# A recommendation tower on one core: rotated copies of the first layer's output by DMA instead of VectorE shuffles

## The chip, the cores and the metric

The kernel runs on one core of one Trainium2 chip. The metric is the device time in microseconds (us) of one execution; lower is better. Each kernel is run several times, and the median is told.

## The reference

1024 rows each have 32 categorical ids and 16 dense numbers. Each id picks a row of 64 numbers from its own table. Two layers then take products of pairs of fields, and a small dense network follows:

```python
e = stack([tbl_f[ids[:, f]] for f in range(32)], axis=1)          # 1024 x 32 x 64
def _cin_layer(h, h0, W, b):
    Wr = W.reshape(W.shape[0], h.shape[1], h0.shape[1])
    return relu(einsum('bhd,bmd,ohm->bod', h, h0, Wr) + b[None, :, None])
x1 = _cin_layer(e, e, W1, b1)                                    # 128 outputs
direct2 = _cin_layer(x1[:, :64], e, W2, b2)                      # 64 x 32 pairs
z = sum(concatenate([x1[:, 64:], direct2], axis=1), axis=-1)     # 1024 x 192
h = relu(concatenate([z, dense_ctx], axis=1) @ W_top1 + b_top1)
h = relu(h @ W_top2 + b_top2)
y = h @ W_top3
```

The first layer is symmetric in its pairs, so each unordered pair of fields is formed once and its two weights are added. Both layers are the work: for every row and each of the 64 places d, the products of all pairs, and a matmul over the pairs.

## The kernel before, in words

**Chunks.** 1024 rows are 8 tiles of 128 rows. A tile's 64 places d are cut into 16 pieces of four, so there are 128 chunks, each with 4 x 128 = 512 columns. In a chunk the partition axis holds fields or pairs of fields. The chunks of a loop are written out in pairs, an even and an odd one, since many buffers come in two (`parity`). The order on each engine is written out by hand; engines meet through semaphores, and each engine works through its own list in order.

**Preparation of a chunk.** GpSimd (POOL) gathers table rows into `land`, two or three fields per chunk for the next tile (L239). SP, the engine that issues plain DMAs, copies `land` to `emb` once per tile (L231). The values of two chunks ahead are split into three bf16 parts: ACT copies the high part (L427), DVE takes the rest (`split_rest`, L535), ACT the middle (L431), DVE the low part (`split_low`, L540). PE transposes the parts into `misc` (L293), ACT copies them to `stack` (L435). From `stack`, 0/1 matrices `sel` make on PE five arrangements of the 32 fields over the 128 partitions: four, y0 to y3, in `ybank` (`make_y`, L298), and one, b, in `misc` (`make_b`, L303), which ACT copies to `bsb` (`copy_b`, L439).

**First layer.** DVE multiplies the four y by `bsb` into `whole` (`product1` with j = 0 to 3, L546); PE applies W1 (`use_l1`, L309 and L316). One part of the pairs needs more care and is made once more as `raw16` (L555) and `p16` (L559). `product1` with j = 0 is `raw16` and then the first `whole`. ACT applies bias and relu and writes the 64 hidden outputs twice, one below the other, to `xr[:, parity, 0]` (`relu_x`, L460), so that they fill 128 partitions.

**Second layer.** 64 x 32 pairs are 16 tiles of 128: four y times four rotated copies of x, `xr[:, parity, a]` with a = 0 to 3. The copies 1 to 3 are made by DVE with `stream_shuffle` (L616), which rotates by a inside each group of 32 partitions. Five of the 16 products are kept in f32 (`whole`, L546): y2 and y3 with the unrotated copy, at the start of a chunk, and y0 with the copies 0, 1, 2 at its end. I call the last three the closing products. The other eleven go in two parts of reduced precision: DVE writes the product to `raw` (L567), ACT rounds it to `high` (L447), POOL subtracts to get `low` (L255), and PE takes three matmuls (L323, L324, L326). I call these eleven the splits 0 to 10; `SPLITS` names y and a of each. Split 0 is (1, 0), so it uses the unrotated copy; splits 1, 2, 3 need the copies 1, 2, 3.

**The list of DVE in a chunk** (`iteration`, L610): split 0; shuffle 1; y2 product; shuffle 2; split 1; y3 product; shuffle 3; splits 2 and 3; `raw16` and `whole` 0 of the next chunk; splits 4 to 6; `whole` 1; `rest` for two chunks ahead; splits 7 to 9; `p16`; `whole` 2 and 3; split 10; additions of sums to `z1` and `z2` (L575; one in an even chunk, two in an odd one); `split_low`; the three closing products. PE's list (L356) begins a chunk with `make_b` for the next one and y0, then split 10 of the chunk before, the products of y2 and y3, then splits 0 to 9 with y1 to y3 and the first layer's matmuls between them, the transposes (L293), and the closing products. `make_b` stands behind the closing products of the chunk before, and `raw16` waits for `copy_b`:

```python
def product1(dve, c, parity, before, j):
    if j == 0:
        dve.wait_ge(s_b, c + 1)
    dve.wait_ge(s_y, YS * c + j + 1)
```

The rings `raw`, `high` and `low` hold eleven tiles, so DVE may run one chunk ahead of POOL and PE. After the last chunk DVE sums over d (L660) and PE and ACT run the dense network (L415, L529).

Of the kernel before, what the change touches and what calls it, by code (L numbers as in the profile page):

```python
# [36 lines left out]
P = 128  # L37
FIELDS = 32
D = 64
# [12 lines left out]
BETA = (31, 30, 16, 13)  # L52
B16 = 2
# [13 lines left out]
GATHER_IN = PER_TILE - 3  # L67
EMB_TILES = 2
# [26 lines left out]
def dlrm_tower(nc, dense, ids, tables, W_top1, b_top1, W_top2, b_top2, W_top3,  # L95
               W1a, W1b, b1, W2, b2, identity, select, out):
    with ExitStack() as ctx:
# [3 lines left out]
        def sem(name):  # L101
            return ctx.enter_context(nc.semaphore(name))
# [54 lines left out]
        def ytile(j, parity):  # L157
            return ybank[:, YS if j == 0 and parity else j, :]
# [33 lines left out]
        s_shuf = sem("s_shuf")  # L192
# [13 lines left out]
        def _(sp):  # L206
# [19 lines left out]
            sp.wait_ge(s_gath, 16 * FIELDS * 2)  # L226
            sp.dma_start(emb[:, :, D:2 * D], land[:, :, :]).then_inc(s_rows, 16)
            with sp.Fori(EMB_TILES, TILES) as t:
                sp.wait_ge(s_gath, t * (16 * FIELDS) + 16 * FIELDS)
                sp.wait_ge(s_parts, t * PER_TILE - PER_TILE)  # L230
                sp.dma_start(emb[:, :, bass.ds(t % EMB_TILES * D, D)], land[:, :, :]).then_inc(s_rows, 16)  # L231
            sp.wait_ge(s_act, 2 * (MT1 + MT2 + 1))
# [345 lines left out]
        def _(dve):  # L578
# [31 lines left out]
            def iteration(c, parity, last1=False, last2=False, first=False):  # L610
# [4 lines left out]
                def shuffle(a):  # L615
                    nc.vector.stream_shuffle(xr[:, parity, a, :], xr[:, parity, 0, :],  # L616
                                             [(i + a) % FIELDS for i in range(FIELDS)]).then_inc(s_shuf, 1)

                for k, (j, a) in enumerate(SPLITS[:-1]):
                    if j == 1 and a:  # L620
                        dve.wait_ge(s_shuf, c * (XS - 1) + a)
                    make_split(dve, c, k, ytile(j, parity), xr[:, parity, a, :])
                    if k == 0:
                        shuffle(1)
                    if k < 2:
                        make_whole(dve, at, k, ytile(k + 2, parity), xr[:, parity, 0, :], wait=not first)
                        shuffle(k + 2)
                    if not last1 and k in LAST_OF:
                        product1(dve, c + 1, 1 - parity, at, LAST_OF.index(k) - 1)
                    if k == LAST_OF[2] and not last2:  # L630
                        split_rest(dve, c + 2)
# [32 lines left out]
            direct, other = slice(HID, P), slice(0, HID)  # L664
            for half in range(NB // HALF):
# [68 lines left out]
```

## Time and profile before

| | |
|---|---|
| median of 3 runs | 2612.32 us |
| lowest, highest | 2611.52, 2613.58 us |
| span of the profiled execution | 2610.4 us, first to last instruction |
| TensorE clock granted | 0.997 of 2.4 GHz |
| loop over chunks, within the span | about 60 to 2550 us |
| busy: PE, weight loads, DVE, ACT, POOL | 2358.5, 1312.0, 2529.2, 1548.9, 2167.8 us |

For the profiled execution the page gives its span alone; what an execution takes around its first and last instruction is seen from the median, 1.9 us above the span. A busy time is a union of an engine's spans, and a matmul's end is modelled, so PE's share is no measure of how close it is to its peak. Instructions of one engine overlap a little: a product on DVE has a span of 0.68 us, but the next one starts 0.60 us after it. So in a chain of work the distance from start to start counts, and the timeline gives it.

### The profile page before, as it was taken

Reading aid. Unit: us, or ns where it says so; the run is one execution under the profiler, and the core shown is the slowest. Engines: PE = TensorE matmul, PEld = TensorE weight load, DVE = VectorE, ACT = ScalarE, POOL = GpSimd, SP = SyncE. Lnnn points to the kernel's source line nnn. Section 1 sums busy time; section 2 is a strip of 40 time slices with the busy share of each in tenths; the row PEclk is TensorE's granted clock in tenths of the full one; section 3 lists DMA queues with packets and bytes.
Section 4 is the critical chain, followed back from the end, with each engine's and each line's share of the span. In section 5 each row is a group of like instructions: output and inputs, shape, how many; then the busy total and the mean of one; then the engine's idle time right before and its main releaser. Section 6 shows DMA issues by size and latency. Waiting matters only on the chain.

```text
span 2610.4 us, 38218 instructions
## 1 busy us (share of the span) xinstructions
PE 2358.5 (90%) x7880; PEld 1312.0 (50%) x7880; DVE 2529.2 (97%) x4057; ACT 1548.9 (59%) x2705; POOL 2167.8 (83%) x1676
## 2 busy tenths in 40 slices
PE   2999999999999999999999999999999999999998
PEld 0555555555555555555555555555555555555553
DVE  3999999999999999999999999999999999999996
ACT  1666666666666655655655665666666666666662
POOL 5988978988888987988888987888878888777772
PEclk9999999999999999999999999999999999999999
DMA  2000000000000000000000000000000000000000
GB/s 64 5 4 5 20 1 4 4 4 20 2 4 5 4 19 3 4 4 5 18 2 5 4 4 18 4 4 5 20 1 5 4 4 20 0 0 0 0 0 0
DMA packets 40292, 19.29 MB, mean 7 GB/s; under 512 B 34801, under 2 KB 35441, under 8 KB 40114
## 3 DMA queue, kind: packets, MB, share of 16 engines
q0 software_dynamic: 8192, 8.40, 1.7%
q1 hardware_dynamic: 32050, 10.45, 1.7%
q14 instruction: 47, 0.39, 0.0%
q8 instruction: 3, 0.05, 0.0%
HBM read 11.49 MB, written 0.00 MB: 4 GB/s over the span
## 4 chain that ended last, share of the span: by engine, by line
PE 46%; DVE 24%; issue 14%; POOL 11%; DVEq 2%; ACT 2%; POOLq 0%; DMA 0%; ACTq 0%
PE acc L309 20%; DVE raw L567 12%; POOL low L255 9%; DVE z L575 5%; PE acc L323 5%; PE acc L326 5%; PE acc L324 5%; PE misc L309 4%; DVE whole L546 4%; PE ybank L298 3%; ACT high L447 2%; PE ybank L415 1%; POOL emb L239 1%; DVE p L559 1%; PE misc L303 1%
## 5 line engine op out<-in xcount | busy, mean ns | idle before, releaser
L255 POOL TENSOR_TENSOR low<-raw,high 128x512 fp32r<-128x512 f32 x1408 | 1922.1, 1394 | 330.1 <-ACT high L447 314.8
L447 ACT CAST high<-raw 128x512 fp32r<-128x512 f32 x1408 | 851.8, 617 | 653.6 <-DVE raw L567 649.8
L567 DVE TENSOR_TENSOR raw<-ybank,xr 128x512 f32<-128x512 f32 x1408 | 900.9, 676 | 5.0 <-ACT xr L460 4.9
L323 PE MATMUL acc<-high,w2h 128*128 128x512 f32 x1408 | 793.4, 563 | 0.0
L309 PE MATMUL acc<-whole,w2t 128*128 128x512 f32 x1280 | 619.8, 606 | 12.1 <-DVE whole L546 11.0
L309 PE MATMUL misc<-whole,w1t 128*128 128x512 f32 x1024 | 530.5, 620 | 30.4 <-DVE whole L546 23.0
L326 PE MATMUL acc<-low,w2h 128*128 128x512 f32 x1408 | 554.5, 394 | 1.2 <-POOL low L255 1.2
L324 PE MATMUL acc<-high,w2l 128*128 128x512 f32 x1408 | 553.0, 393 | 0.0
L546 DVE TENSOR_TENSOR whole<-ybank,xr 128x512 f32<-128x512 f32 x640 | 412.1, 675 | 0.0
L546 DVE TENSOR_TENSOR whole<-ybank,bsb 128x512 f32<-128x512 f32 x512 | 340.7, 687 | 8.1
L309 PEld LDWEIGHTS acc<-whole,w2t 128*128 128x128 f32 x1280 | 227.4, 189 | 239.1 <-DVE whole L546 138.7
L323 PEld LDWEIGHTS acc<-high,w2h 128*128 128x128 f32 x1408 | 265.7, 189 | 130.2 <-issue 92.9
L324 PEld LDWEIGHTS acc<-high,w2l 128*128 128x128 f32 x1408 | 267.3, 190 | 120.4 <-issue 92.8
L298 PE MATMUL ybank<-stack_raw,sel 96*128 96x512 bf16 x512 | 198.8, 390 | 119.2 <-DVE raw L567 119.0
L326 PEld LDWEIGHTS acc<-low,w2h 128*128 128x128 f32 x1408 | 264.2, 188 | 65.6 <-POOL low L255 3.3
L616 DVE STREAM_SHUFFLE xr<-xr 128x512 f32<-128x512 f32 x384 | 279.9, 729 | 0.0
L309 PEld LDWEIGHTS misc<-whole,w1t 128*128 128x128 f32 x1024 | 173.8, 189 | 195.3 <-DVE whole L546 156.2
L239 POOL DMA_INDIRECT land<-in_tbl,idxs x224 | 213.4, 953 | 54.4 <-issue 50.0
L575 DVE TENSOR_TENSOR z<-z,d 128x512 f32 (+1 forms) x192 | 247.7, 1316 | 0.8 <-ACT d L474 0.8
L298 PEld LDWEIGHTS ybank<-stack_raw,sel 96*128 96x128 bf16 x512 | 49.7, 97 | 365.8 <-DVE raw L567 321.9
L460 ACT ACTIVATE xr<-misc,bias 64x512 f32<-64x512 f32 x256 | 174.8, 683 | 36.6 <-PE misc L309 33.4
L540 DVE TENSOR_TENSOR parts<-rest,parts 128x128 bf16<-128x128 f32 x128 | 173.2, 1353 | 0.7 <-ACT parts L431 0.7
(49 smaller groups left out, 1243.7 us busy)
## 6 DMA issues: line engine op xcount, KB each, us to landing
emb<-land SPq DMA_DIRECT2D x7, 1024.0 KB, 5.4
land<-in_tbl,idxs POOLq DMA_INDIRECT x224, 2.4
w2t<-in_W SPq DMA_DIRECT2D x1, 1024.0 KB, 6.5
emb<-in_tbl,idxs POOLq DMA_INDIRECT x32, 2.5
wt<-in_W_top SPq DMA_DIRECT2D x1, 512.0 KB, 6.9
w1t<-in_W1a SPq DMA_DIRECT2D x1, 320.0 KB, 3.5
whole<-in_W1b SPq DMA_DIRECT2D x1, 256.0 KB, 4.1
wt<-in_W_top SPq DMA_DIRECT2D x1, 256.0 KB, 7.0
```

Source lines behind the costliest of these rows:

```text
L239: nc.gpsimd.indirect_dma_start(to[:, f, 0:D], None, tables[f], bass.IndirectOffsetOnAxis(idxs[:, f:f + 1].bitcast(U32), 0)).then_inc(s_gat ...
L255: nc.gpsimd.tensor_tensor(low[:, i % PART_RING, :], raw[:, i % RAW_RING, :], high[:, i % PART_RING, :].bitcast(F32), ALU.subtract)\
L298: nc.tensor.matmul(ytile(j, parity), sel[:, j, :], stack[:, parity, :], start=True, stop=True).then_inc(s_y, 1)
L309: nc.tensor.matmul(psum, weights, whole[:, (k - L1_AT) % WHOLE_RING, :], start=start, stop=stop)\
L323: nc.tensor.matmul(psum, w2h[:, k, :], high[:, slot, :], start=False, stop=False)
L324: nc.tensor.matmul(psum, w2l[:, k, :], high[:, slot, :], start=False, stop=False)
L326: nc.tensor.matmul(psum, w2h[:, k, :], low[:, slot, :], start=False, stop=last)\
L447: nc.scalar.copy(high[:, i % PART_RING, :], raw[:, i % RAW_RING, :]).then_inc(s_high, 1)
L546: nc.vector.tensor_tensor(whole[:, (k - L1_AT) % WHOLE_RING, :], y, x, ALU.mult).then_inc(s_whole, 1)
L567: nc.vector.tensor_tensor(raw[:, k % RAW_RING, :], y, x, ALU.mult).then_inc(s_raw, 1)
L575: nc.vector.tensor_tensor(here, here, d[:, :], ALU.add).then_inc(done, 1)
L616: nc.vector.stream_shuffle(xr[:, parity, a, :], xr[:, parity, 0, :], [(i + a) % FIELDS for i in range(FIELDS)]).then_inc(s_shuf, 1)
```

## The change

The rotated copies of x are no longer made by DVE. SP, once both relu activations of a chunk are done, issues six DMAs inside SBUF: for each a = 1, 2, 3 one that moves rows a x 16 and up to the front, and one for the rows that wrap around. They rotate by 16 a over all 128 partitions (the 64 hidden outputs stand there twice). The arrangements y0 to y3 and b are laid out anew, group by group of 16 partitions (`Y_TURN`, `B_TURN`), so that all pairs still occur once; `select` and the weights follow. In DVE's list the two f32 products with the unrotated copy and then `product1(0)` of the next chunk, which is `raw16` and `whole` 0, come right after split 0; then DVE waits for all six DMAs, and splits 1 to 6 follow without anything between. The rest of the list stays. SP's copy of `land` to `emb` now stands between the rotations of the chunks 13 and 14 of a tile. Ahead of the final sums DVE waits once for its own `whole` products.

```diff
-            sp.wait_ge(s_gath, 16 * FIELDS * 2)
-            sp.dma_start(emb[:, :, D:2 * D], land[:, :, :]).then_inc(s_rows, 16)
-            with sp.Fori(EMB_TILES, TILES) as t:
+            def rotate(c, parity):
+                sp.wait_ge(s_x, 2 * c + 2)
+                for a in range(1, XS):
+                    turn = a * TURN
+                    sp.dma_start(xr[0:P - turn, parity, a, :], xr[turn:P, parity, 0, :]).then_inc(s_rot, 16)
+                    sp.dma_start(xr[P - turn:P, parity, a, :], xr[0:turn, parity, 0, :]).then_inc(s_rot, 16)
+
+            def next_tile(t):
                 sp.wait_ge(s_gath, t * (16 * FIELDS) + 16 * FIELDS)
-                sp.wait_ge(s_parts, t * PER_TILE - PER_TILE)
+                if not (isinstance(t, int) and t < EMB_TILES):
+                    sp.wait_ge(s_parts, t * PER_TILE - PER_TILE)
                 sp.dma_start(emb[:, :, bass.ds(t % EMB_TILES * D, D)], land[:, :, :]).then_inc(s_rows, 16)
+
+            for c in range(PER_TILE):
+                rotate(c, c % 2)
+                if c == ROWS_AT:
+                    next_tile(1)
...
                 for k, (j, a) in enumerate(SPLITS[:-1]):
-                    if j == 1 and a:
-                        dve.wait_ge(s_shuf, c * (XS - 1) + a)
                     make_split(dve, c, k, ytile(j, parity), xr[:, parity, a, :])
                     if k == 0:
-                        shuffle(1)
-                    if k < 2:
-                        make_whole(dve, at, k, ytile(k + 2, parity), xr[:, parity, 0, :], wait=not first)
-                        shuffle(k + 2)
-                    if not last1 and k in LAST_OF:
+                        for w in range(2):
+                            make_whole(dve, at, w, ytile(w + 2, parity), xr[:, parity, 0, :], wait=not first)
+                        if not last1:
+                            product1(dve, c + 1, 1 - parity, at, 0)
+                        dve.wait_ge(s_rot, (c + 1) * (16 * 2 * (XS - 1)))
+                    if not last1 and k in LAST_OF[2:]:
                         product1(dve, c + 1, 1 - parity, at, LAST_OF.index(k) - 1)
```

DVE's list, from the first split of chunk 1 on (the loop repeats it). `raw<-ybank,xr` is a split, `whole<-ybank,xr` a product with x, `stack_raw<-ybank,bsb` is `raw16`, `whole<-ybank,bsb` a product of the first layer. Before:

```order
L567 TENSOR_TENSOR raw<-ybank,xr 128x512
L616 STREAM_SHUFFLE xr<-xr 128x512
L546 TENSOR_TENSOR whole<-ybank,xr 128x512
L616 STREAM_SHUFFLE xr<-xr 128x512
L567 TENSOR_TENSOR raw<-ybank,xr 128x512
L546 TENSOR_TENSOR whole<-ybank,xr 128x512
L616 STREAM_SHUFFLE xr<-xr 128x512
L567 TENSOR_TENSOR raw<-ybank,xr 128x512 x2
L555 TENSOR_TENSOR stack_raw<-ybank,bsb 32x512
L546 TENSOR_TENSOR whole<-ybank,bsb 128x512
L567 TENSOR_TENSOR raw<-ybank,xr 128x512 x3
L546 TENSOR_TENSOR whole<-ybank,bsb 128x512
```

After, the same stretch (the lines of the changed file stand 24 further down):

```order
L591 TENSOR_TENSOR raw<-ybank,xr 128x512
L570 TENSOR_TENSOR whole<-ybank,xr 128x512 x2
L579 TENSOR_TENSOR stack_raw<-ybank,bsb 32x512
L570 TENSOR_TENSOR whole<-ybank,bsb 128x512
L591 TENSOR_TENSOR raw<-ybank,xr 128x512 x6
L570 TENSOR_TENSOR whole<-ybank,bsb 128x512
L559 TENSOR_TENSOR rest<-emb,parts 128x128
```

The three shuffles are gone, `raw16` has moved from behind three rotated splits to a place ahead of all of them, and the splits 1 to 6 stand in one run.

SP's list, behind the loads of the start. Before, it is one copy per tile, in a loop:

```order
L230 ISA
L231 ISA
L231 DMA emb<-land 128x32x64
L228 REGISTER_ALU
L228 COMPARE_AND_BRANCH
L233 DMA out<-land 1x1024
```

After, here around chunk 13 of the first tile:

```order
L236 DMA xr<-xr 112x512
L237 DMA xr<-xr 16x512
L236 DMA xr<-xr 96x512
L237 DMA xr<-xr 32x512
L236 DMA xr<-xr 80x512
L237 DMA xr<-xr 48x512
L243 DMA emb<-land 128x32x64
L236 DMA xr<-xr 112x512
```

Six DMAs per chunk stand on SP now, and the copy to `emb` is behind those of chunk 13. PE, ACT and POOL keep their lists.

## Rows read from the trace of the kernel before

**Rows 1.** The page: busy time of each engine; the group of the shuffles.

```profile
PE 2358.5 (90%) x7880; PEld 1312.0 (50%) x7880; DVE 2529.2 (97%) x4057; ACT 1548.9 (59%) x2705; POOL 2167.8 (83%) x1676
...
L616 DVE STREAM_SHUFFLE xr<-xr 128x512 f32<-128x512 f32 x384 | 279.9, 729 | 0.0
```

**Rows 2.** Windows, first to last `raw16` in a chunk: busy us (count), clock, DMA share.

```profile
65.10:2537.70 2472.60, 2283.38 (x7690) 1276.91 (x7689) 2456.73 (x3968) 1512.22 (x2646) 2108.28 (x1616) 1.00 0.03 6
```

**Rows 3.** Timeline of DVE, two chunks: start us, us, engine, line, op, tiles.

```profile
1313.91 0.68 DVE L567 TENSOR_TENSOR raw<-ybank,xr 128x512 f32<-128x512 f32 x1
...
1316.37 0.67 DVE L567 TENSOR_TENSOR raw<-ybank,xr 128x512 f32<-128x512 f32 x1
...
1319.49 0.68 DVE L555 TENSOR_TENSOR stack_raw<-ybank,bsb 32x512 f32<-32x512 f32 x1
1320.21 0.69 DVE L546 TENSOR_TENSOR whole<-ybank,bsb 128x512 f32<-128x512 f32 x1
1320.81 1.88 DVE L567 TENSOR_TENSOR raw<-ybank,xr 128x512 f32<-128x512 f32 x3
...
1323.21 0.62 DVE L535 TENSOR_TENSOR rest<-emb,parts 128x128 f32<-128x128 bf16 x1
...
1332.71 0.68 DVE L567 TENSOR_TENSOR raw<-ybank,xr 128x512 f32<-128x512 f32 x1
...
1339.61 1.88 DVE L567 TENSOR_TENSOR raw<-ybank,xr 128x512 f32<-128x512 f32 x3
...
1351.38 1.87 DVE L546 TENSOR_TENSOR whole<-ybank,xr 128x512 f32<-128x512 f32 x3
1353.18 0.68 DVE L567 TENSOR_TENSOR raw<-ybank,xr 128x512 f32<-128x512 f32 x1
```

**Rows 4.** Timeline of POOL in the same two chunks.

```profile
1317.92 1.28 POOL L255 TENSOR_TENSOR low<-raw,high 128x512 fp32r<-128x512 f32 x1 [1.16 <-ACT high L447]
1319.75 12.41 POOL L255 TENSOR_TENSOR low<-raw,high 128x512 fp32r<-128x512 f32 x9 [0.54 <-ACT high L447]
...
1338.54 12.78 POOL L255 TENSOR_TENSOR low<-raw,high 128x512 fp32r<-128x512 f32 x9 [0.55 <-ACT high L447]
```

**Rows 5.** Timeline of ACT in the same two chunks and the start of the next.

```profile
1315.94 0.59 ACT L439 COPY bsb<-misc 128x512 f32<-128x512 f32 x1 [0.63 <-PE misc L303]
1317.15 0.62 ACT L447 CAST high<-raw 128x512 fp32r<-128x512 f32 x1 [0.62 <-DVE raw L567]
...
1329.55 1.39 ACT L460 ACTIVATE xr<-misc,bias 64x512 f32<-64x512 f32 x2 [0.23 <-PE misc L309]
...
1335.37 0.59 ACT L439 COPY bsb<-misc 128x512 f32<-128x512 f32 x1 [1.25 <-PE misc L303]
...
1355.22 0.59 ACT L439 COPY bsb<-misc 128x512 f32<-128x512 f32 x1 [0.64 <-PE misc L303]
```

**Rows 6.** Timeline of PE at the turn of the short chunk.

```profile
1331.87 0.39 PE L326 MATMUL acc<-low,w2h 128*128 128x512 f32 x1
...
1334.95 0.38 PE L303 MATMUL misc<-stack_raw,sel 96*128 96x512 bf16 x1
```

**Rows 7.** One line at a time: count, then ns least/median/most, first and last start.

```profile
L575 DVE TENSOR_TENSOR z<-z,d x192: 683/1103/1783, 91.0 to 2575.0; 128x512 f32 x186, 128x512 f32<-128x512 f32 x6
...
L540 DVE TENSOR_TENSOR parts<-rest,parts x128: 291/1373/1384, 46.5 to 2529.1; 128x128 bf16<-128x128 f32 x128
...
L535 DVE TENSOR_TENSOR rest<-emb,parts x128: 356/621/920, 45.8 to 2521.0; 128x128 f32<-128x128 bf16 x124, 128x128 f32<-128x128 f32 x4
```

**Rows 8.** Timeline of SP at the start: issues of DMAs.

```profile
3.76 0.43 SPq L213 DMA_DIRECT2D bias<-in_L_rec_b  x1
...
5.34 1.08 SPq L218 DMA_DIRECT2D wt<-in_W_top  x1
```

**Rows 9.** DMA issues: count, KB, median us to landing.

```profile
emb<-land SPq DMA_DIRECT2D x7, 1024.0 KB, 5.4
...
idx<-in_ids SPq DMA_DIRECT2D x1, 128.0 KB, 2.3
```

More of the change, by code:

```diff
@@ L51 @@
 YS, XS = 4, 4
-BETA = (31, 30, 16, 13)
-B16 = 2
+TURN = 16
+Y_TURN = (((0, 7), (0, 6), (1, 5), (1, 15)), ((1, 8), (0, 12), (0, 15), (1, 3)),
[3 rows of a table added]
+B_TURN = ((0, 6), (1, 3), (0, 15), (1, 0), (0, 12), (1, 13), (0, 0), (1, 14))
+B16 = 1
 SPLITS = ((1, 0), (1, 1), (1, 2), (1, 3), (2, 1), (2, 2), (2, 3), (3, 1), (3, 2), (3, 3), (0, 3))
@@ L67 @@
 GATHER_IN = PER_TILE - 3
+ROWS_AT = GATHER_IN
 EMB_TILES = 2
@@ L191, in dlrm_tower @@
         s_x = sem("s_x")
-        s_shuf = sem("s_shuf")
+        s_rot = sem("s_rot")
         s_d1 = sem("s_d1")
@@ L664, in _ @@
             direct, other = slice(HID, P), slice(0, HID)
+            dve.wait_ge(s_whole, whole_before(CHUNKS - 1))
             for half in range(NB // HALF):
@@ L685, with turned @@
     from concourse.bass_utils import run_bass_kernel_spmd
-    select = np.zeros((PARTS * FIELDS, YS + 1, 4, FIELDS), np.float32)
-    for j in range(YS + 1):
-        for q in range(4):
-            turn = BETA[q] if j == YS else 4 * j + 16 * (q // 2)
-            for i in range(FIELDS):
-                select[(i + turn) % FIELDS::FIELDS, j, q, i] = 1.0
-    def pair_rows(q, i, j, a):
-        y = (i + 4 * j + 16 * (q // 2)) % FIELDS
-        return (32 * (q % 2) + (i + a) % FIELDS, y)
-    q, i = (v.reshape(-1) for v in np.meshgrid(np.arange(4), np.arange(FIELDS), indexing="ij"))
+    group, lane = np.divmod(np.arange(P), TURN)
+    def turned(turns):
+        half, turn = np.array(turns)[group].T
+        return TURN * half + (lane + turn) % TURN
+    ys = [turned([of[j] for of in Y_TURN]) for j in range(YS)]
+    bs = turned(B_TURN)
+    select = np.zeros((PARTS * FIELDS, YS + 1, P), np.float32)
+    for j, fields in enumerate([*ys, bs]):
+        for part in range(PARTS):
+            select[part * FIELDS + fields, j, np.arange(P)] = 1.0
     w1 = np.asarray(inputs["L0_rec_W1"]).reshape(CIN, FIELDS, FIELDS)
@@ L705 @@
     for j in range(YS):
-        y, b = (i + 4 * j + 16 * (q // 2)) % FIELDS, (i + np.array(BETA)[q]) % FIELDS
-        w1a[:, j], w1b[:, j] = w1[:, y, b].T, w1[:, b, y].T
-    w1b[B16 * FIELDS:(B16 + 1) * FIELDS, 0] = 0
-    first = np.arange(FIELDS)
+        w1a[:, j] = w1[:, ys[j], bs].T
+        w1b[:, j] = np.where((ys[j] == bs)[:, None], 0, w1[:, bs, ys[j]].T)
     for part in (1, 2, 3):
-        w1a[part * FIELDS:(part + 1) * FIELDS, YS] = w1[:, first, (first + 16) % FIELDS].T
-    w2p = np.stack([w2[(slice(None), *pair_rows(q, i, j, a))].T for j in range(YS) for a in range(XS)], axis=1)
+        w1a[part * FIELDS:(part + 1) * FIELDS, YS] = w1[:, ys[0][0:FIELDS], bs[B16 * FIELDS:(B16 + 1) * FIELDS]].T
+    w2p = np.stack([w2[:, (np.arange(P) + TURN * a) % HID, ys[j]].T for j in range(YS) for a in range(XS)], axis=1)
     arrays = {f"tbl_{f}": np.ascontiguousarray(inputs[f"tbl_{f}"]) for f in range(FIELDS)}
```

10 lines of the change are left out of this document (7 added, 3 removed), and 3 rows, old and new, of the table Y_TURN.

## Prediction

> **What bounds the kernel now.** I read the page first. VectorE (DVE) is busy 97% of the span, GpSimd (POOL) 83%, TensorE (PE) 90%, and 384 shuffles stand among DVE's groups [rows 1]. The windows view says the same of the loop alone: between the first `raw16` product (at 65.1 us) that is made inside a chunk and the last one (2537.7 us) lie 126 chunks and 2472.6 us, 19.62 us each, with DVE busy 2456.7 us of them [rows 2]. DVE's timeline then shows one short chunk (even; one addition to `z1`/`z2`), 1313.91 to 1332.71, 18.80 us, and one long chunk (odd; two additions), to 1353.18, 20.47 us [rows 3]. The pair takes 39.27 us, and DVE waits nowhere in it. So DVE's own list of work is the bound, and the three shuffles per chunk are on it. POOL, in contrast, waits before its first products and then subtracts nine `low` tiles without a gap, 12.41 us in the short chunk and 12.78 us in the long one [rows 4]; PE and ACT have their waits too.
>
> **What goes.** From the first split of a chunk to `raw16` DVE now needs 5.58 us (1313.91 to 1319.49) [rows 3]: six products and three shuffles. A product follows the one before it after 0.60 us (1320.21 to 1320.81), the first after 0.61, so the shuffles take 5.58 - 3.6 = about 1.9 us of the path, not 3 x 0.729, since they overlap their neighbours. If nothing else changed, a pair would take 39.27 - 3.8 = 35.5 us.
>
> **What comes: a loop through `bsb`.** The product `raw16` of the next chunk (L555) needs the copy `bsb` (L439). The copy needs the matmul L303, which PE issues only after the three `acc<-whole` products that close the chunk before. In the short chunk shown, that copy ended at 1315.94 + 0.59 = 1316.53, or 2.62 us after the chunk's first split; in the long one at 1335.96, or 3.25 us after it [rows 3, 5]. Now `raw16` comes 5.58 us in and never meets the copy. After the change it is fourth, 1.8 us in, and behind it in DVE's order stand every rotated split and so all but one of POOL's tiles. That closes a loop that did not exist: copy `bsb`, `raw16`, split 1, its `high`, nine `low` tiles, PE's split 9, the transposes, the closing products, L303, copy `bsb`. Its length, for a short chunk:
> - copy to `raw16`: 0.10, the delay from a product's end (1316.37 + 0.67) to its `high` (1317.15) [rows 3, 5];
> - `raw16` and the first `bsb` product: 1.32 (1319.49 to 1320.81) [rows 3];
> - split 1 to its `low`: 1.55 (1316.37 to 1317.92) [rows 3, 4];
> - nine `low` tiles: 12.41. The run shown is tiles 2 to 10; after the change it is tiles 1 to 9, but DVE's `rest`, `p16`, one addition to z and `parts` fall into it, as they do now [rows 4];
> - the last `low` to PE's L326: 0.05, an estimate below the 0.10 above; L326 to L303, with transposes and closing products: 3.08 (1331.87 to 1334.95) [rows 6];
> - L303 to the end of the copy: 1.01 (1334.95 to 1335.96) [rows 5, 6].
>
> Sum: 19.52 us. In a long chunk the same way with 12.78 gives 19.89 us. There another path is longer. From split 4 to the closing products DVE takes 11.77 us now (1339.61 to 1351.38), and that list is unchanged; splits 1 to 3 go ahead of it, 1.80 us. From the first closing product to the end of the copy it is 4.43 us (1351.38 to 1355.22 + 0.59) [rows 3, 5]. With 0.10 and 1.32 this is 19.42 us, plus what `rest` (L535) loses.
>
> **What `rest` loses.** L535, L540 and L575 read both operands from SBUF, and their times spread: 356 to 920 ns, 291 to 1384, 683 to 1783 [rows 7]. The least are from stretches where POOL did nothing; the rest waited for POOL's tile of 1.28 us (the row of 1317.92) [rows 4]. Today `rest` starts at 1323.21, late in a tile, and takes 0.62. After the change it stands 6 splits and a product after split 1, 4.2 us, and the tiles of POOL start 1.55 us after split 1 and then every 1.24 us (my estimate from 1.28 with its small overlap): `rest` is asked for 0.2 us after the start of the third and waits about 1.0 us, then runs 0.36. It ends 0.7 us later than it does now, with 0.05 more for the next such instruction, `p16` (an estimate). So the long path is 19.42 + 0.75 = 20.17 us. The bounds of this term are 0 (it hits a gap) and 1.0. The Trainium skill, "SBUF — State Buffer", on the ports that VectorE and GpSimd share, says that a VectorE instruction with two SBUF inputs and a GpSimd instruction exclude each other for the whole instruction and the loser blocks. By that rule the wait is the full remainder of the tile, as I take it; by today's row alone (0.62) the long chunk would be the 19.89 us of POOL's way. The trace agrees with the rule as far as the spread of L540, 291 to 1384 ns, goes. A short chunk has 1.67 us less on DVE's way, 18.5, so its 19.52 stands.
>
> **The six DMAs.** They start when both `xr` activations are done. Now that is at 1329.55 + 1.39 = 1330.94, or 10.13 us after split 4 (1320.81) [rows 3, 5]; after the change it is 1.80 + 10.13 + 0.75 = 12.7 us after split 1. The next split 1 comes at least 19.5 us after this one, so the six have 6.8 us, 7.2 on average. SP issues a DMA in 0.43 us, worst 1.08 [rows 8]; a copy of 1024 KB inside SBUF lands 5.4 us after its issue, one of 128 KB from HBM after 2.3 [rows 9]. The six move 768 KB. Issue of five and landing of the last: 5 x 0.47 + 2.5 = 4.9 us; lower bound 2.3 + 5 x 0.43 = 4.5, upper 5 x 1.08 + 2.5 = 7.9. I take 4.9, since the rows of SP are mostly near 0.43. So they are hidden by 2 us, and DVE's wait for `bsb` is that cover: at 35.5 us a pair (17.8 a chunk) they would be 5.1 us and only just hidden. SP also issues the 1024 KB copy to `emb` in chunk 13 of a tile, behind that chunk's six; it has most of a chunk to land, so it costs nothing. POOL's gathers share the 16 DMA engines, busy 3% of the loop [rows 2]; nothing.
>
> **Field layout, `select`, weights.** They change values and partitions, not counts or shapes: nothing. The added wait for `s_whole` at the end is for long done work: nothing. At the start split 1 of chunk 0 waits for the first rotation, yet `raw16` comes 2.2 us earlier; at the end three more splits follow `raw16`, about 1.9 us more. Together about nothing.
>
> **Sum.** A pair takes 19.52 + 20.17 = 39.69 us against 39.27, +0.42; 63 pairs give +26 us on the span of 2610.4, so 2637. The median of the runs, 2612.3, lies 1.9 us above that span; I add the same and forecast **2639 us**, 1.0% slower. DVE's 3.8 us per pair are given back as a wait for `bsb`. The forecast's own range: with no loss at `rest` the pair is 39.41, +9 us; with 0.3 us per chunk of error either way in the chain (seven terms, several read from one place) it is +-38. That is 2590 to 2680.
>
> **Rivals.**
> - A: the loop does not bind, since `bsb` is there in time or DVE runs ahead. Then DVE or POOL bounds. POOL's 11 tiles (12.41 x 11/9 = 15.2) and 2.5 gathers of about 1.25 us in 13 of 16 chunks come to 18.3 us, and a chunk cannot be shorter there: 2612 - 1.3 x 126 = 2448. For it: DVE's list is 97% of today's time. Against it: the copy ends 2.6 to 3.3 us in, after the 1.8 at which it will be wanted. Chance 0.10.
> - B: the loop binds, but POOL's nine tiles run as its isolated ones do, 1.28 each: 11.5 us, because the DVE instructions fall otherwise. The loop is then 18.6 us in short chunks and, without a wait in `rest`, at most 19.4 in long ones, and less where z waits less too: 2490 to 2540. Against it: every one of these DVE instructions still has to run between split 1 and the closing products, while POOL is never idle. Chance 0.10.
> - C, slower by another mechanism: the rotated copies are late. It decides above 7.2 us from activation to landing. If each issue takes the 1.08 us of the worst row and DVE's wait moves to `s_rot`: 6 x 1.08 + 2.5 = 9.0 us, 1.8 x 126 = +227, 2839. Chance 0.08.
> - D: the six do not overlap, each takes the 2.3 us of a small transfer: 13.8 us, 6.6 over, +832, about 3440. The Trainium skill, "DMA: Bandwidth & Descriptors", rules for kernel authors, advises against two transfers to disjoint parts of the partitions, as they serialize over the same engines. The rows of SP speak against a full serialization: issues follow at half a microsecond, and 1024 KB land in 5.4. Chance 0.02.
>
> **Chances and range.** The forecast's mechanism has 0.70: 0.10 of it below no change, 0.08 within 0.2% (what can be told from no change here, about 5 us), 0.52 above. With A and B faster is 0.30, same 0.08, and with C and D slower is 0.62. The range reaches from B, 2490, to 2700; it leaves out A, C and D.
>
> **What would show it.** Right: DVE idle about 1.9 us per chunk before `raw16`, released by ACT's `bsb`; no wait of DVE for a DMA; the nine `low` tiles still 12.4 to 12.8 us; L535 near 1.3 us; a period of 19.5 and 20.2 in turn. Wrong: DVE still over 95% busy (A), `low` tiles at 1.29 throughout (B), or DVE released by xr's DMAs before split 1 (C, D).

## Result and profile after

The changed kernel takes 2641.8 us (median of 4 runs, 2640.4 to 2642.7) against 2612.2 us for the kernel before on the same chip. The ratio is 1.0111, with a 95% interval of 1.0097 to 1.0126: 1.1% slower, 3 us above the forecast. The profiled execution has a span of 2640.8 us (2610.4 before) at a granted clock of 0.997.

The page after, three groups of it. The first line is the busy time of each engine; in the others stand the group, its count, busy us and mean ns, then the idle time just before and its releaser.
```profile
PE 2353.4 (89%) x7880; PEld 1323.1 (50%) x7880; DVE 2373.9 (90%) x3289; ACT 1512.9 (57%) x2705; POOL 2163.3 (82%) x1676
...
L579 DVE TENSOR_TENSOR stack_raw<-ybank,bsb 32x512 f32<-32x512 f32 x128 | 87.5, 683 | 184.9 <-ACT bsb L463 184.9
...
L559 DVE TENSOR_TENSOR rest<-emb,parts 128x128 f32<-128x128 bf16 (+1 forms) x128 | 165.2, 1290 | 30.5 <-ACT parts L507 30.5
```
DVE was busy 97% in [rows 1] and is at 90% now. The 279.9 us of shuffles have gone, DVE's busy time fell by only 155.3 us, because the shuffles had overlapped their neighbours and `rest` grew from 0.62 to 1.3 us. In exchange 184.9 us of waiting for `bsb` have come, 1.44 us for each of 128 (1.9 forecast). DVE waits for the rotation only in the first and the last chunk (1.0 and 5.0 us); this is the table of waits after (us in total, times, longest):
```profile
DVE stack_raw L579 <- ACT bsb L463: 184.9, 128, 3.2
PEld acc L350 <- POOL low L279: 170.2, 261, 1.1
```
The windows view after, from the first to the last `raw16` inside a chunk, as in [rows 2]:
```profile
62.95:2562.45 2499.50, 2275.50 (x7686) 1286.77 (x7685) 2305.73 (x3213) 1476.84 (x2645) 2104.35 (x1617) 1.00 0.15 46
```
126 chunks now take 2499.5 us, 19.84 each against 19.62: +26.9 us. The remaining +3.5 us lie outside. The first `raw16` comes 2.2 us earlier (62.95 against 65.10), and from the last one to the end of the span it is 78.4 us instead of 72.7. The DMA share rose from 0.03 to 0.15.

DVE's timeline after, over a long and a short chunk (start us, us, engine, line, op, tiles, in brackets idle before and releaser), answers to [rows 3]:
```profile
1313.31 3.67 DVE L591 TENSOR_TENSOR raw<-ybank,xr 128x512 f32<-128x512 f32 x6
...
1317.49 1.32 DVE L559 TENSOR_TENSOR rest<-emb,parts 128x128 f32<-128x128 bf16 x1
...
1327.58 1.87 DVE L570 TENSOR_TENSOR whole<-ybank,xr 128x512 f32<-128x512 f32 x3
...
1332.14 0.68 DVE L579 TENSOR_TENSOR stack_raw<-ybank,bsb 32x512 f32<-32x512 f32 x1 [0.91 <-ACT bsb L463]
1332.86 0.69 DVE L570 TENSOR_TENSOR whole<-ybank,bsb 128x512 f32<-128x512 f32 x1
1333.47 3.67 DVE L591 TENSOR_TENSOR raw<-ybank,xr 128x512 f32<-128x512 f32 x6
...
1351.66 0.69 DVE L579 TENSOR_TENSOR stack_raw<-ybank,bsb 32x512 f32<-32x512 f32 x1 [1.94 <-ACT bsb L463]
```
POOL, PE and ACT in the same stretch, answering to [rows 4], [rows 6] and [rows 5]:
```profile
1314.87 13.92 POOL L279 TENSOR_TENSOR low<-raw,high 128x512 fp32r<-128x512 f32 x10 [3.81 <-ACT high L471]
...
1335.03 13.49 POOL L279 TENSOR_TENSOR low<-raw,high 128x512 fp32r<-128x512 f32 x10 [2.81 <-ACT high L471]
```
```profile
1327.56 0.50 PE L350 MATMUL acc<-low,w2h 128*128 128x512 f32 x1 [0.55 <-POOL low L279]
...
1330.99 0.38 PE L327 MATMUL misc<-stack_raw,sel 96*128 96x512 bf16 x1
...
1347.34 0.50 PE L350 MATMUL acc<-low,w2h 128*128 128x512 f32 x1
...
1350.53 0.38 PE L327 MATMUL misc<-stack_raw,sel 96*128 96x512 bf16 x1
```
```profile
1331.40 0.59 ACT L463 COPY bsb<-misc 128x512 f32<-128x512 f32 x1 [0.63 <-PE misc L327]
...
1344.70 1.39 ACT L484 ACTIVATE xr<-misc,bias 64x512 f32<-64x512 f32 x2 [0.23 <-PE misc L333]
...
1350.95 0.59 ACT L463 COPY bsb<-misc 128x512 f32<-128x512 f32 x1 [1.62 <-PE misc L327]
```
The loop of the short chunk can be read off step by step. `raw16` starts at 1332.14, split 1 at 1333.47 (1.33), its `low` at 1335.03 (1.56). PE's product with the ninth `low` tile is at 1347.34, 12.31 later (12.25 for the nine tiles and 0.06 behind them), and L327 at 1350.53 (3.19). The copy ends at 1351.54 (1.01), and the next `raw16` starts at 1351.66 (0.12). Together 19.52 us. In the long chunk DVE's own list sets the end: the closing products come at 1327.58, the copy ends at 1331.99 (4.41 later), `raw16` follows at 1332.14. The chain of the shown long chunk is 1.33 + 14.27 + 4.41 + 0.15 = 20.16 us. This repeats: over all 126 chunks the periods of `raw16` alternate, 19.52 and 20.15 us in the mean.

### The profile page after: what moved, and what is told of

Same layout as the page of the kernel before. It is cut to its first block, busy times and chain, and to the rows that moved or that the text cites. A ratio compares the mean times of both kernels' runs of the same rounds, so it can differ in the third digit from the quotient of the medians.

```text
span 2640.8 us, 38061 instructions
## 1 busy us (share of the span) xinstructions
PE 2353.4 (89%) x7880; PEld 1323.1 (50%) x7880; DVE 2373.9 (90%) x3289; ACT 1512.9 (57%) x2705; POOL 2163.3 (82%) x1676
## 2 busy tenths in 40 slices
DMA packets 101734, 120.02 MB, mean 45 GB/s; under 512 B 47089, under 2 KB 47729, under 8 KB 101554
## 4 chain that ended last, share of the span: by engine, by line
issue 26%; DVE 21%; POOL 20%; PE 18%; ACT 6%; SPq 3%; DMA 3%; DVEq 2%; POOLq 0%; ACTq 0%
POOL low L279 18%; DVE raw L591 16%; PE acc L333 9%; DVE whole L570 3%; DMA xr<-xr 3%; PE misc L333 2%; ACT high L471 2%; PE acc L350 2%; ACT bsb L463 2%; SPq L236 2%; ACT xr L484 1%; DVEq L590 1%; PE ybank L439 1%; DVE rest L559 1%; SPq L237 1%
## 5 line engine op out<-in xcount | busy, mean ns | idle before, releaser
L471 ACT CAST high<-raw 128x512 fp32r<-128x512 f32 x1408 | 826.2, 617 | 660.2 <-DVE raw L591 654.5
L591 DVE TENSOR_TENSOR raw<-ybank,xr 128x512 f32<-128x512 f32 x1408 | 881.7, 677 | 11.4 <-DMA xr<-xr 6.1
L350 PE MATMUL acc<-low,w2h 128*128 128x512 f32 x1408 | 583.0, 414 | 59.2 <-POOL low L279 43.6
L333 PE MATMUL acc<-whole,w2t 128*128 128x512 f32 x1280 | 602.9, 601 | 1.4
L333 PE MATMUL misc<-whole,w1t 128*128 128x512 f32 x1024 | 517.7, 608 | 0.6 <-DVE whole L570 0.6
L570 DVE TENSOR_TENSOR whole<-ybank,xr 128x512 f32<-128x512 f32 x640 | 402.4, 674 | 0.0
L333 PEld LDWEIGHTS acc<-whole,w2t 128*128 128x128 f32 x1280 | 232.5, 189 | 206.2 <-issue 135.3
L579 DVE TENSOR_TENSOR stack_raw<-ybank,bsb 32x512 f32<-32x512 f32 x128 | 87.5, 683 | 184.9 <-ACT bsb L463 184.9
L333 PEld LDWEIGHTS misc<-whole,w1t 128*128 128x128 f32 x1024 | 183.9, 189 | 116.6 <-DVE whole L570 73.0
L559 DVE TENSOR_TENSOR rest<-emb,parts 128x128 f32<-128x128 bf16 (+1 forms) x128 | 165.2, 1290 | 30.5 <-ACT parts L507 30.5
```

The lines of the kernel that those rows point to most:

```text
L333: nc.tensor.matmul(psum, weights, whole[:, (k - L1_AT) % WHOLE_RING, :], start=start, stop=stop)\
L350: nc.tensor.matmul(psum, w2h[:, k, :], low[:, slot, :], start=False, stop=last)\
L471: nc.scalar.copy(high[:, i % PART_RING, :], raw[:, i % RAW_RING, :]).then_inc(s_high, 1)
L570: nc.vector.tensor_tensor(whole[:, (k - L1_AT) % WHOLE_RING, :], y, x, ALU.mult).then_inc(s_whole, 1)
L591: nc.vector.tensor_tensor(raw[:, k % RAW_RING, :], y, x, ALU.mult).then_inc(s_raw, 1)
```

## Experiments

Each ran beside the kernel before, whose medians were 2612 to 2613.4 us. The last column has the mean short and the mean long period of `raw16`, over 63 of each; in the kernel before they are 18.74 and 20.51 us, in the change 19.52 and 20.15. The granted clock was 0.997 to 0.999 but for e10 (0.982), e11 (0.968), e12 (0.979) and e13 (0.965).

| label | edit | median us | ratio, 95% interval | short / long period, us |
|---|---|---|---|---|
| e1_no_rotation | no rotation | 2635.2 | 1.0084, 1.0068 to 1.0101 | 19.50 / 20.15 |
| e2_product_back | `raw16` late again | 2628.4 | 1.0057, 1.0040 to 1.0074 | 19.75 / 19.68 |
| e3_rest_later | `rest` one split later | 2641.7 | 1.0106, 1.0089 to 1.0123 | 19.51 / 20.15 |
| e4_b_early | L327 two closing products earlier | 2518.5 | 0.9635, 0.9619 to 0.9651 | 17.81 / 19.93 |
| e5_b_early_late | L327 one closing product earlier | 2535.1 | 0.9703, 0.9689 to 0.9718 | 18.66 / 19.34 |
| e7_before_b_early | e4's edit in the kernel before | 2612.7 | 1.0001, 0.9991 to 1.0010 | 18.74 / 20.50 |
| e8_sums_moved | z additions before `raw16` | 2548.9 | 0.9759, 0.9742 to 0.9775 | 19.11 / 19.10 |
| e9_b_early_sums_moved | e4 and e8 | 2459.0 | 0.9415, 0.9400 to 0.9431 | 18.40 / 18.37 |
| e10_product_back_three | e2, a semaphore per copy | 2585.9 | 0.9906, 0.9882 to 0.9930 | 18.34 / 20.48 |
| e11_three_b_early_sums | e9, a semaphore per copy | 2589.8 | 0.9918, 0.9904 to 0.9931 | 17.39 / 21.44 |
| e12_product_back_three_sums | e10 and e8 | 2563.9 | 0.9817, 0.9800 to 0.9834 | 18.09 / 20.36 |
| e13_order_alone | before, with the new order alone | 2719.2 | 1.0410, 1.0394 to 1.0426 | 19.72 / 21.19 |

### Is it the DMAs or the loop?

**e1_no_rotation.** The copies are not made, and the splits and closing products read the unrotated one; SP's copy to `emb` stands in a loop again, as in the kernel before. This kernel leaves the rotation out, so its output is not that of the reference.
```diff
-                    sp.dma_start(xr[0:P - turn, parity, a, :], xr[turn:P, parity, 0, :]).then_inc(s_rot, 16)
-                    sp.dma_start(xr[P - turn:P, parity, a, :], xr[0:turn, parity, 0, :]).then_inc(s_rot, 16)
...
-                        dve.wait_ge(s_rot, (c + 1) * (16 * 2 * (XS - 1)))
```


> The six DMAs per chunk and DVE's wait for them are taken out; the splits and the closing products read the unrotated copy of x in place of the rotated ones, so this kernel leaves the rotation out of the computation. Order of the products as in the change. Theory 1 (the loop through bsb sets the pace, the DMAs are hidden): 2639 to 2645 us, as the change, chunks of 19.5 and 20.2 us, and DVE idle 1.5 us per chunk before raw16. Theory 2 (the transfers cost the time, by their lateness or by disturbing others): back to 2610 us or below, down to 2400 if DVE's list is all that is left.

The periods stay as they were, within 0.02 us, and so does the wait:
```profile
DVE stack_raw L561 <- ACT bsb L445: 184.4, 128, 3.2
```
In the loop the six DMAs cost next to nothing, although they add 101 MB of traffic (the pages give 120.02 MB with them and 19.29 without): its 126 chunks take 2498.0 us here and 2499.5 with them. The medians differ by 6.6 us and the two profiled spans by 8.5, of which 7 lie at the two ends. From the last chunk's first product to the end of the span it is 59.2 us here and 64.9 with the rotation, and at the start split 1 of chunk 0 no longer waits for it.

**e2_product_back.** The three rotated copies still come by DMA, but `raw16` is back behind split 3.
```diff
-                        if not last1:
-                            product1(dve, c + 1, 1 - parity, at, 0)
                         dve.wait_ge(s_rot, (c + 1) * (16 * 2 * (XS - 1)))
-                    if not last1 and k in LAST_OF[2:]:
+                    if not last1 and k in LAST_OF:
```


> The rotation by DMA stays, but raw16 and the first bsb product go back behind split 3, as before. Theory 1: DVE no longer waits for bsb. Instead the rotation is in a loop of its own: split 1 to the end of the xr activations 1.8 + 1.32 + 10.13 + 0.75 = 14.0 us, then 5.6 us to the landing (65.39 - 59.80 in chunk 0 of the change), so 19.65 us per chunk, DVE released by the DMAs before split 1; about 2620 us. Theory 2 (the transfers only disturb): as the change, 2642, with no wait for a DMA. Theory 3 (raw16 ahead of the splits is the whole loss, the DMAs are far from late): 2450 to 2500 us.

The mean period is 19.72 us (19.65 expected); there is no wait for `bsb` any more, and another one has its place:
```profile
DVE raw L591 <- DMA xr<-xr: 184.1, 128, 4.7
```
Without the loop through `bsb` a second one binds, through the rotation: activation of `xr`, the six DMAs (split 1 starts 5.9 us after the activation in the mean, 5.6 at least), split 1, and what follows until the next activation ends (13.85 us; together 19.72). It is only 0.12 us per chunk shorter than the first. That is why putting the product back gains only 13 us over the change and leaves the kernel slower than before.

**e13_order_alone.** The shuffles of the kernel before, with the two `whole` products and `raw16` put right behind the first split, as in the change.
```diff
                     if k == 0:
                         shuffle(1)
+                        for w in range(2):
+                            make_whole(dve, at, w, ytile(w + 2, parity), xr[:, parity, 0, :], wait=not first)
+                            shuffle(w + 2)
+                        if not last1:
+                            product1(dve, c + 1, 1 - parity, at, 0)
-                    if k < 2:
-                        make_whole(dve, at, k, ytile(k + 2, parity), xr[:, parity, 0, :], wait=not first)
-                        shuffle(k + 2)
-                    if not last1 and k in LAST_OF:
+                    if not last1 and k in LAST_OF[2:]:
```


> The other half of the change alone: the kernel before, with its shuffles, but with both products with the unrotated copy and then raw16 and the first bsb product ahead of split 1. With the shuffles ahead of it raw16 comes 3.7 us after the first split, later than the copy bsb at 2.6 to 3.3 us, so that loop should not bind, while DVE's list of 18.80 and 20.47 us grows by what rest waits for POOL in its new place, 0.7 us: 19.5 and 21.2 us, about 2700 us, rest at 1.3 us. Rival (the order costs nothing as long as bsb is not waited for): 2613.

2719 us, 107 above the kernel before. Taken in this order, the change is the sum of two large steps: the order costs 107 us, and replacing the shuffles by DMAs in that order gives back 77 (2719 to 2642). Taken the other way round, by e2, the DMAs in the old order cost 16 us and the new order then 13; the two parts do not simply add. `rest` takes 1.3 us here too, which is 0.7 us of each chunk. Another part is PE's clock, which plays no part in the change itself (0.997 there): in 51 of the 63 short periods PE ran for a while at 1.2 GHz, and these take 19.79 us, the other 12 19.42. `bsb` is then late for the next `raw16`, in long chunks alone (its copy ends 3.98 us after the first split, where `raw16` could start at 3.81):
```profile
DVE stack_raw L555 <- ACT bsb L439: 21.9, 53, 2.8
```
So about 19 of the 107 us are the clock's, by 51 x 0.37 and by these waits (all but 2.8 us at the start).

### Moving the copy

**e4_b_early.** PE makes `b` and the first y behind the first closing product instead of behind the third, so two of the three closing products leave the loop through `bsb`; the transposes and the first closing product stay in it. ACT copies `b` ahead of the next chunk's first `high` and not behind it.
```diff
+                        if a == 1 and not last2:
+                            pe.wait_ge(s_whole, at + (L1_AT + YS + E_WHOLE))
+                            make_b(pe, c + 2, parity)
+                            make_y(0, parity)
...
-                if not last:
-                    make_b(pe, c + 1, 1 - parity)
-                    make_y(0, 1 - parity)
...
-                    if i == 0 and not last1:
-                        copy_b(act, c + 1, 1 - parity)
...
                     copy_stack(act, c + 2, parity)
+                    copy_b(act, c + 2, parity)
```


> The change with make_b and y0 of two chunks ahead issued on PE behind the first closing product in place of behind the third, and copy_b on ACT ahead of the next chunk's first high. Theory 1 (the loop copy, raw16, splits, nine low tiles, closing products, L303 sets the pace): 1.76 us of PE leave the loop in short chunks; long chunks meet DVE's own list, about 19.3 us; short ones fall to 17.8 to 18.5, where the rotation's loop of 12.7 + 5.6 = 18.3 us is next. Mean 18.6 to 18.9: 2480 to 2525 us. Theory 2 (the transfers are the cause): 2642, unchanged.

2518.5 us, 123 below the change and 95 below the kernel before beside it. PE in e4 behind a short chunk (a closing product is two matmuls of L333):
```profile
1286.92 0.49 PE L350 MATMUL acc<-low,w2h 128*128 128x512 f32 x1 [0.17 <-POOL low L279]
...
1287.50 1.08 PE L333 MATMUL acc<-whole,w2t 128*128 128x512 f32 x2
1288.42 0.38 PE L327 MATMUL misc<-stack_raw,sel 96*128 96x512 bf16 x1
```
From the ninth `low` product to L327 it is 1.50 us, where the change has 3.19, and the short period is 1.71 us less. Waits of e4 that remain on DVE, of `bsb` and of the rotation:
```profile
DVE stack_raw L582 <- ACT bsb L466: 20.4, 65, 2.8
...
DVE raw L594 <- DMA xr<-xr: 39.4, 65, 4.3
```
184.9 us of waiting for `bsb` have become 20.4, and DVE is busy 95% of the span. Each wait now comes in one chunk of two: the loop through `bsb` still just sets the short period, while the long one is set by DVE's own list and the rotation.

**e5_b_early_late.** The same with `a == 2`: one closing product later.

> As e4_b_early, but make_b and y0 stand behind the second closing product in place of the first, so half of the PE work leaves the loop: 0.88 us less per chunk than the change, 18.64 and 19.3 us, 2530 us. If e4 gained by anything else than the length of the loop (say by ACT's order), this one is at 2518 too.

18.66 and 19.34 us: the periods are 0.86 and 0.82 us below those of the change, about the time of one closing product (two matmuls 0.43 us apart). e4, two products, took 1.71 us off the short period. ACT's order is that of e4 in both, so the difference between them is the place of L327. That each step of one product moves the short period by its own time is what an instruction in the loop does.

**e7_before_b_early.** The control: e4's edit in the kernel before.

> The kernel before with the PE and ACT edit of e4_b_early alone (make_b and y0 behind the first closing product, copy_b ahead of the first high). Theory 1: before the change nobody waits for bsb, which is there 2.3 us before raw16 wants it, so nothing moves: 2610 to 2616 us. Rival (the edit of e4 is good by itself, by what it does for PE or ACT): 2520 to 2580 us.

2612.7 us, ratio 1.0001. The copy is ready 1.15 and 1.55 us after a chunk's first split instead of 2.62 and 3.25, and `raw16` still comes 5.57 us after it. So the early `b` is worth nothing in itself; it is worth 123 us where `raw16` waits for it.

### What lengthens the loop

**e3_rest_later.** `rest` one split later, where by the prediction's grid of tiles it would ask late in one.
```diff
-                    if k == LAST_OF[2] and not last2:
+                    if k == LAST_OF[2] + 1 and not last2:
                         split_rest(dve, c + 2)
```


> The change with split_rest behind split 7 in place of split 6, 0.6 us later against POOL's tiles. Theory 1 (in long chunks DVE's way through rest sets the loop, and rest waits for the rest of a tile): rest takes 0.7 us in place of 1.32, long chunks fall from 20.17 to 19.89 us (POOL's way), short ones stay at 19.52; 0.28 x 63 = 18 us less, 2624. Rival (rest is off the path, or its time is its own): 2642, rest at 1.32.

A miss: 2641.7 us, where 2624 was expected. Source lines of e3, `rest` and `p16` (count, ns least/median/most):
```profile
L559 DVE TENSOR_TENSOR rest<-emb,parts x128: 358/717/732, 45.9 to 2547.5; 128x128 f32<-128x128 bf16 x124, 128x128 f32<-128x128 f32 x4
...
L583 DVE TENSOR_TENSOR p<-stack_raw,p x128: 686/1707/1723, 51.8 to 2568.8; 32x512 fp32r<-32x512 f32 x128
```
`rest` lost its 0.6 us as expected (1315 to 717 ns), but `p16` behind it went from 1098 ns to 1707, and the periods moved by 0.01 us at most. The wait is not a property of one instruction: all that read two SBUF operands wait for the same train of POOL tiles. In the long chunk the last of them, `parts`, gets in with the end of the ninth tile wherever the others stood (in the change it ends at 1327.65, the tile at 1327.51), and the short chunk's length is that of the nine tiles itself.

**e8_sums_moved.** The additions to z stand in the gap where DVE waits for `bsb` and POOL is idle.
```diff
-                if not last1:
-                    add_sums()
...
+                        if parity and not last1:
+                            add_z(dve, c, z1, d1, s_d1, s_z1, c // 2)
+                        if not (isinstance(c, int) and c < 2):
+                            add_z(dve, c - 2, z2, d2, s_d2, s_z2, c - 2)
```
(`add_z` of z2 is thus a chunk later; chunks 2 and 3 are written out.)

> The change with the additions to z1 and z2 behind the two products with the unrotated copy, ahead of raw16, where DVE waits for bsb (z1 of the same chunk, z2 of two chunks before). Theory 1, with the part that VectorE's two-operand instructions and POOL's tiles hold each other up: the nine low tiles lose one stretched tile, 12.25 to 11.8 us, and DVE's way in long chunks is off the path, so both chunks take about 19.05 us; 2540 us. Rival (in long chunks only DVE's own amount of work counts): short chunks stay at 19.52, long ones fall to 19.5; 2600 us.

2548.9 us. Source lines of e8, z and `parts`:
```profile
L599 DVE TENSOR_TENSOR z<-z,d x192: 678/682/999, 78.8 to 2511.1; 128x512 f32 x183, 128x512 f32<-128x512 f32 x9
...
L564 DVE TENSOR_TENSOR parts<-rest,parts x128: 292/698/706, 47.3 to 2462.2; 128x128 bf16<-128x128 f32 x128
```
An addition takes 682 ns instead of 1102, `parts` 698 instead of 1368, and POOL's nine tiles take 11.80 us instead of 12.25 and 12.64. Long and short chunks are alike, 19.11 and 19.10 us, as they must be once the second addition is off the path. `rest` itself still takes 1314 ns. DVE still waits 281.7 us for `bsb`, so the loop through it still binds, shorter by what POOL's tiles lost.

**e9_b_early_sums_moved.** Both edits.

> Both e4_b_early and e8_sums_moved. The loop through bsb is 17.3 to 17.8 us, DVE's list about 17.2 and 18.4 us in short and long chunks, POOL's tiles and gathers 18.2, the rotation's loop 12.7 + 5.6 = 18.3 us. So 18.3 to 18.5 us per chunk, 2450 to 2475 us, with DVE waiting for the DMAs. If the additions cost nothing beyond their own place (no holding up), it stays near 2518.

2459.0 us, 5.9% below the kernel before and 6.9% below the change: the fastest of all. The mean period is 18.39 us. What is left of waiting on DVE is the rotation before all, and `bsb`:
```profile
DVE raw L594 <- DMA xr<-xr: 115.9, 127, 3.1
...
DVE stack_raw L582 <- ACT bsb L466: 65.7, 128, 2.8
```
The rotation's loop has this length: split 1 starts 5.77 us after the activation and the next activation ends 12.62 us after split 1, together 18.39. It is not POOL's work that sets it: POOL is idle for 0.9 us even of the periods with three gathers, and in the last tile, which has none, the period is still 18.24 us, with POOL idle for 3.9 us of it.

### A semaphore for each rotated copy

Three experiments let splits 1, 2 and 3 wait for their own copy alone (the part on SP, with a semaphore for each copy, is left out here).
```diff
...
+                    if j == 1 and a:
+                        dve.wait_ge(s_rot[a - 1], (c + 1) * 32)
                     make_split(dve, c, k, ytile(j, parity), xr[:, parity, a, :])
```


> e2_product_back with one semaphore for each rotated copy, so that split 1 waits for two DMAs, split 2 for the next two and split 3 for the last. If the wait for the six DMAs sets the pace of e2 (19.7 us), the loop for split 1 falls to 14.0 + 3 = 17 us, for split 3 to about 18.4, and DVE's list is the bound, 17.6 and 19.9 us: 2500 to 2530 us. If not, 2628.

> e10_product_back_three with the additions to z1 and z2 moved as in e8. In e10 long chunks took 20.7 us in the mean, with rest at up to 3.3 us. Without the additions behind split 10 DVE's list is 17.2 and 18.4 us; the rotation's loop for split 3 is 18.4: 2450 to 2480 us if rest waits once at most, above 2500 us if it waits 3.3 us in most long chunks.

> e9_b_early_sums_moved with one semaphore for each rotated copy. In e9 DVE waits 0.9 us per chunk for the six DMAs. Splits 1 and 2 can now start before the last two have landed, so that the rotation's loop falls below 18 us; then POOL's tiles and gathers (18.2 us in chunks with 2.5 gathers) and DVE's list are next: 17.9 to 18.2 us per chunk, 2405 to 2440 us. If rest meets POOL as badly as in e10 (waits of up to 3.3 us), 2460 or more.

Neither branch of e10 came true. e11 fell into its second one, 2460 or more, but by far more than the 3.3 us named there, and of e12 the second branch came true. Every short period became shorter than in the kernel that each was made from (e2's 19.75 to 18.34; e9's 18.40 to 17.39), so the wait for the rotation does give time back. The long periods became much longer: 20.48 and 21.44 us. DVE in e10, then POOL in e10, at one such place:
```profile
1370.81 3.32 DVE L559 TENSOR_TENSOR rest<-emb,parts 128x128 f32<-128x128 bf16 x1
```
```profile
1365.27 8.69 POOL L279 TENSOR_TENSOR low<-raw,high 128x512 fp32r<-128x512 f32 x7
...
1375.60 1.28 POOL L279 TENSOR_TENSOR low<-raw,high 128x512 fp32r<-128x512 f32 x1 [1.64 <-ACT high L471]
```
`rest` is asked for at 1370.81 and ends at 1374.13, after POOL has finished three more tiles of an unbroken run of seven (to 1373.96). In e11 it is worse. Source line of `rest` in e11:
```profile
L562 DVE TENSOR_TENSOR rest<-emb,parts x128: 358/1329/5880, 46.3 to 2496.8; 128x128 f32<-128x128 bf16 x122, 128x128 f32<-128x128 f32 x6
```
It takes 5.8 us in 42 chunks, and about 3.3 us in 37 of e10 and 40 of e12. The traces show what ends these waits. In all 119 chunks `rest` gets in only when POOL has worked off every tile that DVE has made and stands idle (1.6 to 2.0 us each time, as in the second row of POOL above): DVE, blocked, makes no more. They show where it happens, too. All 119 are long chunks in which POOL went from three gathers into its tiles without a pause, 2.4 to 2.8 us after split 1 instead of 1.56; of the other chunks only six (four of e10, two of e12) were like that, and in these `rest` asked later in a tile, 0.74 to 0.79 us after its start, than in any of the 119 (0.42 to 0.73). The place in the tile alone does not decide: where POOL had paused, asking at 0.5 to 0.7 us cost one tile's end and no more (0.9 us at most in e10). Why DVE loses to one tile where POOL had paused and to all of them where it had not is open.

A second cost follows from the first. PE, which waits up to 3.6 us for DVE's products meanwhile in e10, is then granted 1.2 GHz for a stretch: its clock falls 1.2 to 3.3 us after the end of `rest` in 26 of the 37 chunks. These take 22.04 us, the other 11 20.96, and the 26 long chunks with a short `rest` 18.73. In e12 the three are 22.01, 20.87 and 18.08 us. In e11 all 42 have both, 23.46 us, and the other 21 long chunks take 17.39.

## Why the prediction held

- **What goes:** 155 us of DVE's busy time, and all the shuffles. The saving was turned into a wait, as forecast.
- **The loop through `bsb`:** shown by e4 (the wait falls from 184.9 to 20.4 us, the time by 123), by e5 (half the step, half the effect on the short period) and by e7 (no effect where `raw16` is late). The short chunk was 19.52 us in the forecast and is 19.52 us in the trace, but two terms of it err in opposite ways: the nine tiles take 12.25 us, not 12.41, and from the last of them to the end of the copy it is 4.25 us, not the 0.05 + 3.08 + 1.01 = 4.14. The rest are errors of some hundredths. That they cancel to the hundredth is luck; that the sum comes within a tenth or two is not.
- **The long chunk:** 20.17 us in the forecast, 20.15 in the mean of the trace. The closing products are 14.27 us behind split 1 (1313.31 to 1327.58), where the forecast has 1.80 + 11.77 + 0.75 = 14.32. `rest` takes 1.32 us in the trace, and about 1.36 was forecast.
- **What `rest` loses:** the size was right, the working was incomplete. It took the loss for that of one instruction; e3 was planned on that, and missed. It shows that the wait moves to `p16` and the time stays. e8 shows that the time falls when the additions are taken out of the train of tiles altogether: they lose nothing then and `parts` 0.4 us instead of 1.1, while `rest` still takes 1.31 us. In the terms of the prediction, the long chunk's "DVE's own list" is a list clocked by POOL's tiles. By the Trainium skill, "SBUF — State Buffer", section "SBUF: two separate sides", whichever of two such instructions starts first has the shared ports for the whole instruction, and the other blocks. The trace agrees as far as one tile goes (1315 ns at the median of `rest` in the change, 364 at least); e10 and e11 show losses of three tiles and more, which the page's rule for a single instruction does not give.
- **The six DMAs:** hidden, but by less than forecast. SP's timeline after, in a short chunk:
```profile
1346.11 0.51 SPq L236 DMA_DIRECT2D xr<-xr  x1
1346.67 0.60 SPq L237 DMA_DIRECT2D xr<-xr  x1
1347.31 0.59 SPq L236 DMA_DIRECT2D xr<-xr  x1
...
1349.21 0.59 SPq L237 DMA_DIRECT2D xr<-xr  x1
```
  Issues follow each other after 0.62 us in the mean, where the prediction took 0.47, the distance of most loads at the start. Where split 1 waits for them, in chunk 0, the time from activation to landing can be read on DVE:
```profile
65.39 3.68 DVE L591 TENSOR_TENSOR raw<-ybank,xr 128x512 f32<-128x512 f32 x6 [1.03 <-DMA xr<-xr]
```
  The activation ended at 59.82, so 5.6 us instead of 4.9; the term of the issues was 0.15 x 5 = 0.8 us short, and the landing of the last took 2.4 us, not 2.5. Split 1 comes 6.9 us after the activation behind a short chunk and 7.6 behind a long one, and 1.3 to 2.0 us of cover are left. Rival C was that near; D was not: all six have landed 2.4 us after the last issue. The prices of both were too low by 27 us: they add the wait to the 2612 us of before, where it would come on top of the forecast's 2639, from whose periods the cover of 7.2 us is taken.
- **Start and end:** "together about nothing" was +3.5 us. The prediction counts 1.9 us for three more splits behind the last `raw16`, but not the three shuffles that the last chunk loses as well, nor its rotation, which no wait for `bsb` hides. In e1, without the rotation, the stretch from the last `raw16` to the end is 72.7 us, just as before the change; so the splits and the shuffles cancel, and the rotation costs 5.6 us there. This is the 3 us by which the forecast was low.
- **The wait before `raw16`:** 1.44 us per chunk, not 1.9. The forecast gave back all of the shuffles' 1.9 us as idle time, but part of it is spent as longer busy time of `rest`: (39.69 - 35.5) / 2 = 2.1 us per chunk less the 0.7 of `rest` is 1.4, by the forecast's own terms.
- **Rivals A and B** did not come about, but their prices can be compared. e9 comes near A's 2448 us with 2459, but not by A's way: POOL is busy only 16.3 us of 18.4 per chunk there, and the rotation's loop sets the pace. B's way, less stretched tiles, is e8: 19.11 us and 2549, a bit above its 2490 to 2540, as the nine tiles come down to 11.80 us and not to 11.5.

What e9 loses to the rotation can be read from e11 where `rest` is not held up. In the last tile, without gathers, a chunk takes 17.40 us in e11 and 18.24 in e9, so the wait for all six copies costs 0.84 us there; with gathers the undisturbed chunks of e11 take 17.4 us too. What stays open is why VectorE loses to a whole run of tiles in some chunks.

## What to carry to other kernels

When instructions are taken off the busiest engine and others moved forward into their place, write down for each moved one what its operand's producer waits for: here a product that moved 3.8 us forward closed a loop over four engines, and its length, not the busiest engine's list, set the time. Such a loop shows only after the change as an idle gap; it can be summed beforehand from the timelines of the kernel before, and what helps is to start its producer earlier (e4: two closing products on PE, 1.71 us of each short period) rather than to undo the move (e2), which here only gave way to the next loop. Instructions that read two SBUF operands on VectorE belonged where GpSimd was idle: shifting one within the run of tiles moved the wait to the next (e3), taking the additions out removed theirs (e8, 93 us).

## What was not expected of the hardware

- VectorE lost to several tiles of GpSimd in a row: `rest`, 0.36 us alone, took 3.3 us in 37 chunks of e10 and 5.8 us in 42 of e11, in the midst of runs of seven tiles of 1.24 us, and always until GpSimd had no tile left. Where GpSimd had paused just before the run, it lost to one tile at most (1.3 us).
- Medians hide this: the median of `rest` in e10 is 0.92 us, less than the 1.32 of the change, and its mean is 1.55.
- 101 MB of copies inside SBUF, with the DMA engines busy 15% of the loop instead of 3%, slowed neither VectorE nor GpSimd: with and without them the nine tiles take 12.25 and 12.64 us, and the periods agree within 0.02 us (e1).
- SP needs 0.62 us from one such issue to the next, against 0.47 for most of the loads at the start (0.59 and 0.43 us are the issues themselves).
